# One Relu for k and q, with the copy of gatedT and its projection moved ahead, in a software-pipelined transformer block

## The chip, the cores and the metric

One core of one Trainium2 chip runs the whole block in one launch. The metric is the time of an execution on the device in microseconds (us); the median of several runs is quoted, and one further execution was taken with a profile. TensorE is PE in the profile (its weight loads are PEld), VectorE is DVE, ScalarE is ACT, GpSimd is POOL and SyncE is SP.

## The reference, cut to what matters

The block has a linear-attention half and a mixture-of-experts half. Sixteen sequences ("batches") of 256 tokens with 128 features go through:

```python
h = _layernorm(x) * (1 + ca) + sa
q = relu(h @ Wq.T); k = relu(h @ Wk.T); v = h @ Wv.T; u = silu(h @ Wu.T)
kv  = k^T v            # per head of 8 features, summed over the 256 tokens
out = srms_norm(q kv) * u
x = x + ga * (out @ Wo.T)
h = _layernorm(x) * (1 + cb) + sb
x = x + gb * one_expert_of_8(h)      # router: argmax of softmax(h @ gate_w); gelu feed-forward 128-512-128
```

The heads are 8 wide, so the kernel computes k^T v for all 128 features at once and masks it down to the heads' blocks. Everything around the change is float32.

## The kernel before

Every batch goes through the first half in steps, and the steps of different batches are interleaved by hand. Each engine runs its own instruction stream, a sequence of 24 turns (0 to 23). In turn t the code under `t.live(s)` works on batch t - s, so one turn holds one step of up to nine batches. Turns 0 to 7 are written out, turns 8 to 15 are two rounds of a loop of four turns, and 16 to 23 are written out again. An engine executes its instructions strictly in the order in which they stand in its `turn` function, and a semaphore wait in front of an instruction holds back everything behind it on that engine. The order inside the turn is the whole schedule. After the turns come 39 expert tiles, which start in turn 20.

The steps of one turn that matter here, on ScalarE in order (lines of the profile):

- `xn` (L583, two operations) normalizes batch t-2; it waits for `shift_done`, which VectorE gave at the end of the turn before (L889).
- `k_sb`, `v_sb`, `qT`, `tanh_u` (L589 to L592) take batch t-3 out of PSUM, 128x256 each; they wait for the projections of the turn before (`kvu_ready`, L1161).
- `gatedT` (L596) copies the transposed gated attention of batch t-5 out of PSUM. It waits for `gatedT_ready`, which TensorE's transposes L1176 give as the very last instructions of the turn before.
- `hT` (L600) for batch t-2, `xn2` (L605, named xn in the profile, two operations) for batch t-7, `probs`, `rows` (L614, L617), `x2` (L623), `h2T` (L627; waits for the transposes L1130 of `xn2`), `sq` and `att_sb` (L632, L633; they wait for the attention product L1155).

On TensorE, in order: transposes of `xn` (L1094); the product of k and v (L1102, waits for `v_done`); the residual and projection of batch t-5 (L1113 and L1116, the latter waits for `gatedT_done`); the first half of the k, v, u projections (L1125, waits for `hT_done` and for the readers of its PSUM bank, `silu_done` and `qT_done`); transposes of `xn2` (L1130, wait for `xn2_done`); the router's ranks (L1142 to L1146); the attention product (L1155, waits for `kv_done`); the q projection and the other half (L1160, L1161); the router's logits (L1170); the transposes of `gated` (L1176, wait for `gated_done` of VectorE).

On VectorE a chain of small operations runs the whole turn. It includes `silu_u` (L804, waits for `tanh_done`), `kv_sb` (L826), the eight links of a Newton root (L738 to L752), `place` (L862, waits for the ranks of L1146), `shift` (L889) and `gated` (L901, waits for POOL's `gain`).

Of the kernel before, what the change touches and what calls it, by code (L numbers as in the profile page):

```python
# [45 lines left out]
PAIR = 2  # L46
# [76 lines left out]
def adaln_block(nc, x, Wq, Wk, Wv, Wu, Wo, gate_w, w1, b1, w2, b2, c, wmod, out):  # L123
# [4 lines left out]
    with ctx:  # L128
        def sb(name, shape, dt=F32):
            return ctx.enter_context(nc.sbuf_tensor(name, shape, dt))  # L130

        def sem(name):
            return ctx.enter_context(nc.semaphore(name))
# [55 lines left out]
        hT = sb("hT", [P, PAIR, SEQ])  # L189
        qT = sb("qT", [P, PAIR, SEQ])  # L190
        k_sb = sb("k_sb", [P, PAIR, T, D])
        v_sb = sb("v_sb", [P, PAIR, T, D])
        tanh_u = sb("tanh_u", [P, PAIR, T, D])
        silu_u = sb("silu_u", [P, PAIR, T, D])
        kv_sb = sb("kv_sb", [P, PAIR, D])
# [32 lines left out]
        start = sb("start", [P, EXPERTS])  # L228
# [67 lines left out]
        xn_done, xnT_ready, hT_done = sem("xn_done"), sem("xnT_ready"), sem("hT_done")  # L296
        kvu_ready, qT_done = sem("kvu_ready"), sem("qT_done")
        k_done, v_done, tanh_done, silu_done = sem("k_done"), sem("v_done"), sem("tanh_done"), sem("silu_done")
        kv_ready, kv_done, att_ready, sq_done = sem("kv_ready"), sem("kv_done"), sem("att_ready"), sem("sq_done")
# [242 lines left out]
        def _(sc):  # L542
# [33 lines left out]
            def turn(t):  # L576
# [3 lines left out]
                if t.live(2):  # L580
                    b, s = t.b(2), t.slot(2)
                    for n in range(T):
                        nc.scalar.activation(xn[:, s % PAIR, n, :], x_sb[:, bass.ds(b, 1), n, :].rearrange("p o d -> p (o d)"), ACT.Identity,  # L583
                                             scale=inv[:, ip, LN1_LO + n:LN1_LO + n + 1],
                                             bias=shift[:, ip, LN1_LO + n:LN1_LO + n + 1]).then_inc(xn_done, 1)
                if t.live(3):
                    b, s = t.b(3), t.slot(3)
                    sc.wait_ge(kvu_ready, b + 1)
                    nc.scalar.activation(k_sb[:, s % PAIR, :, :], kvu_ps[:, :, 0:D], ACT.Relu).then_inc(k_done, 1)  # L589
                    nc.scalar.activation(v_sb[:, s % PAIR, :, :], kvu_ps[:, :, D:2 * D], ACT.Copy).then_inc(v_done, 1)  # L590
                    nc.scalar.activation(qT[:, s % PAIR, :].rearrange("p (n k) -> p n k", n=T), qT_ps, ACT.Relu).then_inc(qT_done, 1)
                    nc.scalar.activation(tanh_u[:, s % PAIR, :, :], kvu_ps[:, :, 2 * D:3 * D], ACT.Tanh, scale=0.5).then_inc(tanh_done, 1)  # L592
                if t.live(5):
                    b, s = t.b(5), t.slot(5)
                    sc.wait_ge(gatedT_ready, b + 1)
                    nc.scalar.activation(gatedT[:, s % PAIR, :], gatedT_ps, ACT.Copy).then_inc(gatedT_done, 1)  # L596
                if t.live(2):
                    b, s = t.b(2), t.slot(2)
                    sc.wait_ge(xnT_ready, b + 1)
                    nc.scalar.activation(hT[:, s % PAIR, :], xnT_ps, ACT.Identity, scale=modT[:, 1, bass.ds(b, 1)],  # L600
                                         bias=modT[:, 0, bass.ds(b, 1)]).then_inc(hT_done, 1)
# [428 lines left out]
        def _(pe):  # L1030
# [58 lines left out]
            def turn(t):  # L1089
                if t.live(2):  # L1090
# [4 lines left out]
                    last.then_inc(xnT_ready, 1)  # L1095
                if t.live(3):
                    b, s = t.b(3), t.slot(3)
                    pe.wait_ge(v_done, b + 1)
                    if not (isinstance(b, int) and b == 0):
                        pe.wait_ge(att_done, b)  # L1100
                    for n in range(T):
                        last = nc.tensor.matmul(kv_ps, k_sb[:, s % PAIR, n, :], v_sb[:, s % PAIR, n, :], start=(n == 0), stop=(n == T - 1))  # L1102
                    last.then_inc(kv_ready, 1)
                if t.live(5):
# [10 lines left out]
                    for n in range(T):  # L1115
                        last = nc.tensor.matmul(proj_ps[:, n * D:(n + 1) * D], gatedT[:, s % PAIR, n * P:(n + 1) * P],  # L1116
                                                wo_gate[:, bass.ds(b, 1), :].rearrange("p o d -> p (o d)"), start=False, stop=(n == T - 1))
                    last.then_inc(proj_ready, 1)
                if t.live(2):
                    b, s = t.b(2), t.slot(2)  # L1120
                    pe.wait_ge(hT_done, b + 1)
                    if not (isinstance(b, int) and b == 0):
                        pe.wait_ge(silu_done, b)
                        pe.wait_ge(qT_done, b)
                    nc.tensor.matmul(kvu_ps[:, 0, :], hT[:, s % PAIR, 0:P], wkvuT[:, :], start=True, stop=True)  # L1125
# [117 lines left out]
```

## Time and profile before

| what | value |
|---|---|
| median of 3 runs | 206.0 us (205.04 to 206.65) |
| the profiled execution | 206.41 us |
| its span in the profile | 204.7 us |
| busy share of the span | PE 85%, PEld 73%, DVE 72%, ACT 69%, POOL 54% |

The span is what the profile covers, from the first instruction to the last; 1.7 us of the profiled execution lie around it. The shares are means over very different stages: the turns fill about the first 125 us, and the expert tiles alone the rest.

### The profile page before, as it was taken

To read this page: it belongs to the slowest core of one execution; us is meant where nothing else is said; L and a number is where in the kernel's file an instruction comes from. 1 tells how busy PE (TensorE), PEld (TensorE's weight loads), DVE (VectorE), ACT (ScalarE), POOL (GpSimd) and SP (SyncE) were. 2 spreads that over 40 slices of the span, in tenths; PEclk is the share of its full clock that TensorE was granted. 3 is DMA by queue.
4 is the path that set the end of the run, shared out by engine and by line. 5 is a ranking of instruction groups with operands and counts; after the bars stand their busy time and mean duration, and the time that the engine had idled before them with its cause. 6 is when DMAs were issued, how large, how long until landed. Compare 5 with 4: busy or idle time off the path is not lost.

```text
span 204.7 us, 6233 instructions
## 1 busy us (share of the span) xinstructions
PE 174.6 (85%) x1313; PEld 148.7 (73%) x1314; DVE 146.3 (72%) x813; ACT 141.3 (69%) x461; POOL 109.6 (54%) x172
## 2 busy tenths in 40 slices
PE   0878888899999999999676889999999999999800
PEld 0644556677777777777566679799999999999700
DVE  1785799989999999899977889665646546556310
ACT  2235756899999999998687846566676766767400
POOL 8212383337665666665874667654635445445430
PEclk9999999999999999999978999999999999999975
DMA  5618487305555455522783233277666454200000
GB/s 161 192 42 225 148 290 141 88 2 182 183 180 179 142 180 180 181 81 95 245 263 100 77 116 111 74 188 196 187 173 170 140 144 115 68 25 30 15 0 0
DMA packets 22297, 27.17 MB, mean 133 GB/s; under 512 B 2727, under 2 KB 18737, under 8 KB 22272
## 3 DMA queue, kind: packets, MB, share of 16 engines
q1 hardware_dynamic: 18240, 16.75, 30.1%
q0 software_dynamic: 3744, 10.01, 13.7%
q8 instruction: 9, 0.15, 0.3%
q14 instruction: 16, 0.13, 0.3%
q10 hardware_dynamic: 288, 0.13, 0.2%
HBM read 16.85 MB, written 10.48 MB: 134 GB/s over the span
## 4 chain that ended last, share of the span: by engine, by line
PE 41%; DVE 21%; ACT 17%; issue 9%; DMA 4%; POOL 2%; DVEq 1%; SPq 1%; ACTq 0%; POOLq 0%
PE ps L1073 14%; PE ps L1085 13%; ACT xn L583 3%; PE ps L1125 3%; ACT hT L600 2%; ACT h2T L627 2%; DMA wmod_sb<-in_L_wmod_dram 2%; ACT xn L605 2%; PE ps L1059 2%; DVE err L740 2%; ACT k_sb L589 1%; PE ps L1116 1%; ACT v_sb L590 1%; DVE gated L901 1%; PE ps L1102 1%
## 5 line engine op out<-in xcount | busy, mean ns | idle before, releaser
L565 ACT ACTIVATE actT<-ps,b1T 128x128 f32<-128x128 f32 x156 | 44.7, 367 | 26.3 <-PE ps L1073 25.4
L478 POOL DMA_INDIRECT out_dram<-res,dst_no x39 | 38.7, 991 | 33.7 <-DVE res L979 23.3
L1073 PE MATMUL ps<-tT,w_tile 128*128 128x128 f32 x312 | 43.3, 281 | 0.3 <-DVE w_tile L966 0.3
L1085 PE MATMUL ps<-w_sb,actT 128*128 x312 | 41.9, 277 | 1.1 <-DVE scaled L976 0.7
L523 POOL DMA_INDIRECT row_table<-rows,row_no x32 | 32.3, 1009 | 19.7 <-POOL rows L513 9.0
L1085 PEld LDWEIGHTS ps<-w_sb,actT 128*128 128x128 f32 x312 | 37.9, 192 | 2.5 <-issue 2.4
L1073 PEld LDWEIGHTS ps<-tT,w_tile 128*128 128x128 f32 x312 | 39.3, 196 | 0.5 <-issue 0.4
L966 DVE COPY w_tile<-w_sb 128x512 f32 x36 | 15.5, 431 | 19.3 <-PE ps L1073 12.3
L488 POOL TENSOR_TENSOR gain<-silu_u,inv 128x256 f32<-128x256 f32 x16 | 10.0, 626 | 23.4 <-DVE inv L752 23.4
L583 ACT ACTIVATE xn<-x_sb,shift,inv 128x128 f32<-128x128 f32 (+1 forms) x32 | 14.0, 488 | 2.9 <-DVE shift L889 2.7
L1125 PE MATMUL ps<-wkvuT,hT 128*128 128x384 f32 x32 | 14.2, 528 | 1.5 <-ACT hT L600 1.3
L605 ACT ACTIVATE xn<-x_sb,shift,inv 128x128 f32<-128x128 f32 x32 | 14.4, 516 | 0.0
L1161 PE MATMUL ps<-wkvuT,hT 128*128 128x384 f32 x32 | 13.6, 509 | 0.0
L974 DVE TENSOR_TENSOR dst_no<-got,skip 128x1 uint32<-128x1 f32 x39 | 6.2, 160 | 10.2 <-PE ps L1087 6.0
L976 DVE SCALAR_TENSOR_TENSOR scaled<-ps,got 128x128 f32<-128x128 f32 x39 | 13.4, 343 | 0.0
L979 DVE TENSOR_TENSOR res<-scaled,got 128x128 f32<-128x128 f32 x39 | 11.6, 297 | 1.3
L1102 PE MATMUL ps<-v_sb,k_sb 128*128 128x128 f32 x64 | 11.1, 296 | 1.3 <-ACT v_sb L590 0.5
L558 ACT ACTIVATE tT<-ps 128x128 f32<-128x128 f32 x39 | 11.3, 290 | 1.2 <-PE ps L1059 1.2
L1170 PEld LDWEIGHTS ps<-ident_gate,h2T 128*128 128x128 f32 x64 | 9.6, 193 | 3.6 <-ACT h2T L627 0.7
L1102 PEld LDWEIGHTS ps<-v_sb,k_sb 128*128 128x128 f32 x64 | 8.3, 190 | 4.6 <-ACT v_sb L590 3.9
L1155 PE MATMUL ps<-kv_sb,qT 128*128 128x128 f32 x64 | 10.8, 291 | 0.8 <-DVE kv_sb L826 0.7
L1059 PE MATMUL ps<-ident_gate,got 128*128 128x128 f32 x39 | 11.0, 281 | 0.5 <-DMA got<-row_table 0.4
(184 smaller groups left out, 419.4 us busy)
## 6 DMA issues: line engine op xcount, KB each, us to landing
got<-row_table SPq DMA_DIRECT2D x39, 193.0 KB, 2.7
w_sb<-in_L_ffn_w_dram SPq DMA_DIRECT2D x16, 256.0 KB
row_table<-got POOLq DMA_DIRECT2D x4, 386.0 KB, 3.7
gateB<-mod_rows SPq DMA_DIRECT2D x4, 256.0 KB, 5.2
x_sb<-in_L_attn_x_dram SPq DMA_DIRECT2D x1, 1024.0 KB, 8.4
gate2B<-mod_rows SPq DMA_DIRECT2D x4, 256.0 KB, 5.1
out_dram<-res,dst_no POOLq DMA_INDIRECT x39
x_sb<-in_L_attn_x_dram SPq DMA_DIRECT2D x1, 512.0 KB, 4.8
```

The lines of the kernel that those rows point to most:

```text
L478: nc.gpsimd.indirect_dma_start(out=out_rows, out_offset=bass.IndirectOffsetOnAxis(ap=dst_no[:, s:s + 1], axis=0), in_=res[:, s, :], in_off ...
L523: nc.gpsimd.indirect_dma_start(out=table, out_offset=bass.IndirectOffsetOnAxis(ap=row_no[:, s, n:n + 1], axis=0), in_=rows[:, s, n, :].bit ...
L565: last = nc.scalar.activation(actT[:, s, ch * P:(ch + 1) * P], hid_ps[:, k % PAIR, ch * P:(ch + 1) * P], ACT.Gelu, bias=b1T[:, bass.ds(e * ...
L583: nc.scalar.activation(xn[:, s % PAIR, n, :], x_sb[:, bass.ds(b, 1), n, :].rearrange("p o d -> p (o d)"), ACT.Identity, scale=inv[:, ip, L ...
L605: nc.scalar.activation(xn2[:, s % PAIR, n, :], x2_sb[:, s, n, :], ACT.Identity, scale=inv[:, ip, LN2_LO + n:LN2_LO + n + 1], bias=shift[:, ...
L966: nc.vector.tensor_copy(w1_tile[:, s, :], w1_sb[:, bass.ds(e * FF, FF)]).then_inc(w1_done, 1)
L1059: nc.tensor.transpose(tT_ps, got[:, k, ROW_H:ROW_H + D], ident[:, :]).then_inc(tT_ready, 1)
L1073: last = nc.tensor.matmul(hid_ps[:, k % PAIR, ch * P:(ch + 1) * P], w1_tile[:, s, ch * P:(ch + 1) * P], tT[:, s, :], start=True, stop=True)
L1085: nc.tensor.matmul(y, actT[:, s, ch * P:(ch + 1) * P], w2_sb[:, bass.ds(e * FF + ch * D, D)], start=(ch == 0), stop=False)
L1102: last = nc.tensor.matmul(kv_ps, k_sb[:, s % PAIR, n, :], v_sb[:, s % PAIR, n, :], start=(n == 0), stop=(n == T - 1))
L1125: nc.tensor.matmul(kvu_ps[:, 0, :], hT[:, s % PAIR, 0:P], wkvuT[:, :], start=True, stop=True)
L1161: nc.tensor.matmul(kvu_ps[:, 1, :], hT[:, s % PAIR, P:2 * P], wkvuT[:, :], start=True, stop=True).then_inc(kvu_ready, 1)
```

## The change

Three edits. The Relu of k and the Relu of q become one ScalarE operation of 128x512 over both PSUM banks, written to one tile `kq_sb`; the semaphores `k_done` and `qT_done` give way to `kq_done`. ScalarE's copy of `gatedT` moves from behind `tanh_u` to a place ahead of the Relu. TensorE's residual and projection of batch t-5 move ahead of the product of k and v. The changed file is one line shorter above, so its lines are one less from there on (its L1175 is L1176 here).

```diff
-        qT = sb("qT", [P, PAIR, SEQ])
-        k_sb = sb("k_sb", [P, PAIR, T, D])
+        kq_sb = sb("kq_sb", [P, PAIR, T, 2, D])
...
+        kq_ps = ps[:, 1:3, :].rearrange("p n (j d) -> p n j d", j=4)[:, :, 0::3, :]
...
-                if t.live(3):
-                    b, s = t.b(3), t.slot(3)
-                    sc.wait_ge(kvu_ready, b + 1)
-                    nc.scalar.activation(k_sb[:, s % PAIR, :, :], kvu_ps[:, :, 0:D], ACT.Relu).then_inc(k_done, 1)
-                    nc.scalar.activation(v_sb[:, s % PAIR, :, :], kvu_ps[:, :, D:2 * D], ACT.Copy).then_inc(v_done, 1)
-                    nc.scalar.activation(qT[:, s % PAIR, :].rearrange("p (n k) -> p n k", n=T), qT_ps, ACT.Relu).then_inc(qT_done, 1)
-                    nc.scalar.activation(tanh_u[:, s % PAIR, :, :], kvu_ps[:, :, 2 * D:3 * D], ACT.Tanh, scale=0.5).then_inc(tanh_done, 1)
                 if t.live(5):
                     b, s = t.b(5), t.slot(5)
                     sc.wait_ge(gatedT_ready, b + 1)
                     nc.scalar.activation(gatedT[:, s % PAIR, :], gatedT_ps, ACT.Copy).then_inc(gatedT_done, 1)
+                if t.live(3):
+                    b, s = t.b(3), t.slot(3)
+                    sc.wait_ge(kvu_ready, b + 1)
+                    nc.scalar.activation(kq_sb[:, s % PAIR, :, :, :], kq_ps, ACT.Relu).then_inc(kq_done, 1)
+                    nc.scalar.activation(v_sb[:, s % PAIR, :, :], kvu_ps[:, :, D:2 * D], ACT.Copy).then_inc(v_done, 1)
+                    nc.scalar.activation(tanh_u[:, s % PAIR, :, :], kvu_ps[:, :, 2 * D:3 * D], ACT.Tanh, scale=0.5).then_inc(tanh_done, 1)
...
-                if t.live(3):
-                    b, s = t.b(3), t.slot(3)
-                    pe.wait_ge(v_done, b + 1)
-                    if not (isinstance(b, int) and b == 0):
-                        pe.wait_ge(att_done, b)
-                    for n in range(T):
-                        last = nc.tensor.matmul(kv_ps, k_sb[:, s % PAIR, n, :], v_sb[:, s % PAIR, n, :], start=(n == 0), stop=(n == T - 1))
-                    last.then_inc(kv_ready, 1)
                 if t.live(5):
...
                     last.then_inc(proj_ready, 1)
+                if t.live(3):
+                    b, s = t.b(3), t.slot(3)
+                    pe.wait_ge(v_done, b + 1)
+                    if not (isinstance(b, int) and b == 0):
+                        pe.wait_ge(att_done, b)
+                    for n in range(T):
+                        last = nc.tensor.matmul(kv_ps, kq_sb[:, s % PAIR, n, 0, :], v_sb[:, s % PAIR, n, :], start=(n == 0), stop=(n == T - 1))
+                    last.then_inc(kv_ready, 1)
```

ScalarE, a turn of the loop before (REGISTER_ALU and ISA are the sequencer's; `xn` stands for L583 and, two at a time, for `xn2` of L605):

```order
L583 ACTIVATE xn<-x_sb,shift,inv 128x128
L589 ACTIVATE k_sb<-ps 128x256
L590 ACTIVATE v_sb<-ps 128x256
L591 ACTIVATE qT<-ps 128x256
L592 ACTIVATE tanh_u<-ps 128x256
L595 REGISTER_ALU
L596 ACTIVATE gatedT<-ps 128x256
L600 ISA
L600 ACTIVATE hT<-ps,modT 128x256
L605 ACTIVATE xn<-x_sb,shift,inv 128x128 x2
```

The same place in the changed kernel:

```order
L583 ACTIVATE xn<-x_sb,shift,inv 128x128
L588 REGISTER_ALU
L589 ACTIVATE gatedT<-ps 128x256
L593 ACTIVATE kq_sb<-ps 128x512
L594 ACTIVATE v_sb<-ps 128x256
L595 ACTIVATE tanh_u<-ps 128x256
L599 ISA
L599 ACTIVATE hT<-ps,modT 128x256
L604 ACTIVATE xn<-x_sb,shift,inv 128x128 x2
```

The copy of `gatedT`, which stood behind four operations, is now the first behind `xn`; the Relu of k and q, `v_sb`, `tanh_u` and all that follows stand behind it.

TensorE, the end of a turn and the start of the next in the loop before (the names behind the arrow are the two operands):

```order
L1170 MATMUL ps<-ident_gate,h2T 128x136 x2
L1176 MATMUL ps<-ident_gate,gated 128x128 x2
L1092 ISA
L1094 MATMUL ps<-ident_gate,xn 128x128 x2
L1102 MATMUL ps<-v_sb,k_sb 128x128 x2
L1113 ISA
L1113 MATMUL ps<-x_sb,ident_gate 128x256
L1116 ISA
L1116 MATMUL ps<-wo_gate,gatedT 128x128 x2
L1121 REGISTER_ALU
L1125 MATMUL ps<-wkvuT,hT 128x384
```

The same place in the changed kernel:

```order
L1169 MATMUL ps<-ident_gate,h2T 128x136 x2
L1175 MATMUL ps<-ident_gate,gated 128x128 x2
L1091 ISA
L1093 MATMUL ps<-ident_gate,xn 128x128 x2
L1104 ISA
L1104 MATMUL ps<-x_sb,ident_gate 128x256
L1107 ISA
L1107 MATMUL ps<-wo_gate,gatedT 128x128 x2
L1116 MATMUL ps<-v_sb,kq_sb 128x128 x2
L1120 REGISTER_ALU
L1124 MATMUL ps<-wkvuT,hT 128x384
```

The product of k and v now stands directly ahead of the k, v, u projection. The transposes of `gated` keep their place as the last work of the turn. VectorE and POOL have the same rows in the same order as before.

## Rows read from the trace of the kernel before

**Rows 1.** Busy time by stretch: us, PE, PEld, DVE, ACT, POOL, PE clock, DMA share, GB/s

```profile
41.07:88.51 47.44, 46.72 (x334) 36.99 (x333) 44.03 (x301) 46.59 (x145) 29.82 (x54) 1.00 0.49 156
62.03:67.74 5.71, 5.66 (x39) 4.43 (x38) 5.43 (x36) 5.27 (x17) 3.43 (x7) 1.00 0.59 173
67.74:72.94 5.20, 5.10 (x37) 3.88 (x37) 4.85 (x36) 5.16 (x16) 3.43 (x7) 1.00 0.48 164
88.51:94.30 5.79, 5.73 (x42) 4.57 (x41) 5.76 (x44) 5.22 (x17) 3.54 (x7) 1.00 0.20 73
104.50:108.50 4.00, 3.79 (x22) 3.40 (x21) 2.71 (x21) 3.20 (x9) 2.32 (x5) 0.58 0.77 232
```

**Rows 2.** ACT in order of time, turn 13: start us, duration us, operation

```profile
68.53 0.36 ACT L589 ACTIVATE k_sb<-ps 128x256 f32<-128x256 f32 x1
...
69.32 0.39 ACT L592 ACTIVATE tanh_u<-ps 128x256 f32<-128x256 f32 x1
69.58 0.40 ACT L596 ACTIVATE gatedT<-ps 128x256 f32<-128x256 f32 x1
69.84 0.59 ACT L600 ACTIVATE hT<-ps,modT 128x256 f32<-128x256 f32 x1
70.29 0.90 ACT L605 ACTIVATE xn<-x_sb,shift,inv 128x128 f32<-128x128 f32 x2
...
72.94 0.88 ACT L583 ACTIVATE xn<-x_sb,shift,inv 128x128 f32 x2
```

**Rows 3.** PE in order of time, turn 13

```profile
69.21 0.71 PE L1102 MATMUL ps<-v_sb,k_sb 128*128 128x128 f32 x4
...
70.67 0.81 PE L1125 MATMUL ps<-wkvuT,hT 128*128 128x384 f32 x2
71.31 0.38 PE L1130 MATMUL ps<-ident_gate,xn 128*128 128x128 f32 x2
...
73.74 0.38 PE L1176 MATMUL ps<-ident_gate,gated 128*128 128x128 f32 x2
```

**Rows 4.** DVE in order of time, turn 13 (in brackets its idle time and what ended it)

```profile
69.74 0.42 DVE L804 SCALAR_TENSOR_TENSOR silu_u<-tanh_u,ps 128x256 f32<-128x256 f32 x1
...
71.84 0.17 DVE L862 TENSOR_TENSOR place<-ps,ends 128x16 f32<-128x16 f32 x1 [0.22 <-PE ps L1146]
```

**Rows 5.** ACT by line and form, the 128x512 copy: busy us, mean ns of one

```profile
L574 ACT ACTIVATE w_tile<-w_sb 128x512 f32 x3 | 1.9, 630 | 0.9 <-issue 0.9
```

**Rows 6.** ACT in order of time, two copies back to back ahead of the turns

```profile
8.18 0.28 ACT L550 ACTIVATE woT<-ps 128x128 f32<-128x128 f32 x1 [5.04 <-PE ps L1044]
8.35 0.27 ACT L551 ACTIVATE wqT<-ps 128x128 f32<-128x128 f32 x1
```

**Rows 7.** PE in order of time, turns 6 and 7

```profile
31.80 0.44 PE L1176 MATMUL ps<-ident_gate,gated 128*128 128x128 f32 x2 [0.99 <-DVE gated L901]
...
33.66 0.88 PE L1125 MATMUL ps<-wkvuT,hT 128*128 128x384 f32 x2
...
37.07 0.44 PE L1176 MATMUL ps<-ident_gate,gated 128*128 128x128 f32 x2 [0.98 <-DVE gated L901]
...
39.65 0.38 PE L1130 MATMUL ps<-ident_gate,xn 128*128 128x128 f32 x2
```

**Rows 8.** ACT in order of time, turns 6 and 7

```profile
32.27 0.38 ACT L596 ACTIVATE gatedT<-ps 128x256 f32<-128x256 f32 x1
...
37.54 0.38 ACT L596 ACTIVATE gatedT<-ps 128x256 f32<-128x256 f32 x1
```

**Rows 9.** PE in order of time, ends of turns 16 and 17

```profile
89.33 0.38 PE L1176 MATMUL ps<-ident_gate,gated 128*128 128x128 f32 x2
...
94.81 0.44 PE L1176 MATMUL ps<-ident_gate,gated 128*128 128x128 f32 x2
```

**Rows 10.** DVE in order of time, turns 17 and 18

```profile
90.68 0.41 DVE L804 SCALAR_TENSOR_TENSOR silu_u<-tanh_u,ps 128x256 f32<-128x256 f32 x1
...
96.11 0.41 DVE L804 SCALAR_TENSOR_TENSOR silu_u<-tanh_u,ps 128x256 f32<-128x256 f32 x1
```

More of the change, by code:

```diff
@@ L296, in adaln_block @@
         xn_done, xnT_ready, hT_done = sem("xn_done"), sem("xnT_ready"), sem("hT_done")
-        kvu_ready, qT_done = sem("kvu_ready"), sem("qT_done")
-        k_done, v_done, tanh_done, silu_done = sem("k_done"), sem("v_done"), sem("tanh_done"), sem("silu_done")
+        kvu_ready, kq_done = sem("kvu_ready"), sem("kq_done")
+        v_done, tanh_done, silu_done = sem("v_done"), sem("tanh_done"), sem("silu_done")
         kv_ready, kv_done, att_ready, sq_done = sem("kv_ready"), sem("kv_done"), sem("att_ready"), sem("sq_done")
@@ L1123, in turn @@
                         pe.wait_ge(silu_done, b)
-                        pe.wait_ge(qT_done, b)
+                        pe.wait_ge(kq_done, b)
                     nc.tensor.matmul(kvu_ps[:, 0, :], hT[:, s % PAIR, 0:P], wkvuT[:, :], start=True, stop=True)
@@ L1151, in turn @@
                     b, s = t.b(3), t.slot(3)
-                    pe.wait_ge(qT_done, b + 1)
+                    pe.wait_ge(kq_done, b + 1)
                     pe.wait_ge(kv_done, b + 1)
                     for n in range(T):
-                        last = nc.tensor.matmul(att_ps[:, n * D:(n + 1) * D], qT[:, s % PAIR, n * P:(n + 1) * P], kv_sb[:, s % PAIR, :], start=True, stop=True)
+                        last = nc.tensor.matmul(att_ps[:, n * D:(n + 1) * D], kq_sb[:, s % PAIR, n, 1, :], kv_sb[:, s % PAIR, :], start=True, stop=True)
                     last.then_inc(att_ready, 1)
```

## The prediction

> **What bounds the kernel now.** I read the stretches first. The nine turns 8 to 16 take 47.44 us, 5.27 each; in them ScalarE is busy 46.59, TensorE 46.72 and VectorE 44.03 [rows 1]. In turn 13 ScalarE works 5.16 of 5.20 us. The turns are therefore a ring in which three engines are nearly full, and the averages over the span hide it. What sets the pace has to be followed from instruction to instruction, so the order of time on each engine came next [rows 2 to 4], and then the turns at the start and the end, which look different [rows 7 to 10].
>
> Rows 2 show ScalarE in turn 13 without a gap: `k_sb` at 68.53, three more operations, `gatedT` at 69.58, that is 1.05 us for four operations of 128x256, or 0.26 each. Then `hT`, 0.45 to the next start, and the two `xn2`, which end at 70.29 + 0.90 = 71.19. TensorE starts L1130 on them at 71.31, 0.12 later [rows 3], and from there it has work back to back up to L1176, which ends at 73.74 + 0.38 = 74.12: 2.81 us. Rows 1 and 2 also tell when ScalarE would want `gatedT` if it stood first: turn 13 starts at 67.74 and `k_sb` comes 0.79 later; turn 14 starts at 72.94, so its first place behind `xn` is free at 73.73. But the data for `gatedT` are there only at 74.12. Before, this did not matter, since the copy came 1.05 us later; now everything on ScalarE stands behind it.
>
> **The change part by part.** *The merged Relu.* It removes one operation a turn. The row with the price of 128x512 is a copy at 630 ns [rows 5], against 0.36 us for `k_sb` [rows 2]: 0.27 more for 256 columns more, so nothing would be saved against another start 0.26 later. Starts back to back give more: 128x128 follows 0.17 behind 128x128 [rows 6], 128x256 takes 0.26, so 0.09 for 128 columns, and 128x512 would take 0.26 + 0.18 = 0.44. I take 0.48, in the middle; it saves 0.04 in a turn, and the bounds are 0.00 and 0.08.
>
> The Trainium skill ("ScalarE: Activation LUTs", What ACT_TABLE_LOAD costs) gives an operation with immediate scale and bias 186 ns plus 0.833 ns per element, with 93 ns of overlap back to back; an estimate from it is 306 ns for each 256-wide one and 520 for the merged one, 93 saved. The trace has 0.26 for the first, so the measurement decides; by the page the time below would be about 0.7 us less.
>
> *The copy ahead of the Relu, on ScalarE.* This is the term that decides. The copy can't start before L1176 of the turn before ends; turn 7 shows how soon after: L1176 ends at 37.07 + 0.44 = 37.51 and `gatedT` starts at 37.54 [rows 7, 8]. Behind it now stand the Relu, `v_sb`, `tanh_u`, `hT` and `xn2`; L1130 waits for `xn2`, and L1176 comes at the end of the same stream of TensorE. That closes a ring of one turn, which before was shorter by the three operations k, v, q and `tanh_u` in front of the copy. Its length: L1130 to the end of L1176 2.81; to the copy 0.03; copy 0.26; Relu 0.48; `v_sb` and `tanh_u` 0.52; `hT` 0.45; `xn2` 0.90; to L1130 0.12. Sum 5.57 us, against 5.20 in turn 13. The wait at the copy is the 0.42 above (74.12 + 0.03 - 73.73), less the 0.04 that the merge gives back.
>
> Is anything later still? TensorE in the new order: `v_sb` starts 0.77 behind L1176 and ends at 1.14, the product of k and v takes 0.71 [rows 3] and is done at 1.9; `hT` ends at 0.77 + 0.52 + 0.59 = 1.88, L1125 starts at 2.0 and takes 0.64 (70.67 to 71.31), so L1130 could start at 2.64, before the 2.76 of the ring. So the projections ahead of the product cost nothing: their 0.75 us (1.46 from L1102 to L1125, less the product's 0.71) fit into the time in which TensorE would wait for `v_sb`, and bring nothing, since L1130 waits for `xn2` anyway. VectorE: `tanh_u` ends 0.39 behind its start, 4.23 us behind L1130, and `silu_u` starts 0.03 later (69.71 to 69.74); `place` comes 0.53 behind the next L1130, at 6.10. That leaves 1.84 between them. Before it was 2.10, of which 0.22 or more was waiting [rows 4], so the work is at most 1.88. VectorE is thus as late as TensorE to within 0.04 a turn.
>
> *Steady turns.* Eight turns become 5.57. Turn 12, the first of the loop's second round, is 5.71 long already [rows 1]; I take what makes it late to run beside most of the new wait, and add 0.05: 5.76 (0.3 more if it does not). Together 8 x 5.57 + 5.76 = 50.32, 2.88 more than 47.44.
>
> *Turns 6 and 7.* Here `gated` is late, L1176 waits 0.99 and 0.98 for it, and the copy is late too, at 32.27 and 37.54 [rows 7, 8]; before, k to `tanh_u` ran during that wait. Now they come behind it: in turn 6 `hT` starts at 32.27 + 0.26 + 0.48 + 0.52 = 33.53, ends at 34.12, L1125 starts at 34.24 and not 33.66: 0.58. In turn 7 `hT` and `xn2` come 1.00 later; `xn2` ends at 37.54 + 0.26 + 1.00 + 0.45 + 0.90 = 40.15, L1130 starts at 40.27 and not 39.65: 0.62. Turn 5 I leave at nothing, as VectorE is behind there; at most it costs the same.
>
> *Turns 17 and 18.* In turn 17 VectorE is busy 5.76 of 5.79 us [rows 1] and is the bound, so what counts is how late `silu_u` comes in its chain. L1176 ends at 89.71; the copy is at 89.74, `tanh_u` at 90.74, its end at 91.13, `silu_u` at 91.16 and not 90.68: 0.48. In the next, 95.25 gives 95.28, 96.28, 96.67 and 96.70, not 96.11: 0.59 [rows 9, 10]. From turn 19 on ScalarE has no k and q; the order there is as before, and the tiles begin that much later.
>
> *Sum.* 2.88 + 0.58 + 0.62 + 0.48 + 0.59 = 5.15, less 0.1 for the merge in turns 3 and 4: 5.05. On the profiled execution, 206.41, that is 211.5. It stood 0.4 above the median, so the time is 211.1.
>
> **The rivals.** *The wait is absorbed, and the kernel is not slower.* If L1176 ended 0.4 earlier, ScalarE would find `gatedT` ready, and only the merge and the freed wait of TensorE would count: 0.04 to 0.08 in some 13 turns, 0.5 to 1.0 less, 205.3. It decides from the point at which the copy starts within 0.05 of the end of `xn`. For it: TensorE no longer stands still for `v_sb`. Against it: L1176 is tied to L1130 by 2.81 us of work without a gap, and L1130 to `xn2`, which is behind the copy.
>
> *Only the steady turns lose.* At the start and the end, VectorE and POOL may have room that I don't see, and 2.9 remain: 208.9. For it: rows 7 show TensorE idle a microsecond. Against it: the idle time is in front of the copy, not behind.
>
> *TensorE's clock falls in the turns.* From 104.50 to 108.50 the granted clock is 0.58, half speed for most of it, after turns in which TensorE had long gaps [rows 1]. With 0.4 us more of waiting in a turn it could fall earlier or again. The 2.81 of one turn would double: 2 to 3 us for each fall, 213.6. Against it: the clock stays at 1.00 in all nine turns, in which TensorE is busy 46.72 of 47.44, and a wait of 0.4 is a small part.
>
> The Trainium skill ("TensorE: Matmul & The Clock Gate", Part 1) has the gate close after idleness, which would speak for this one; that the new waits are enough no run here shows yet.
>
> **How the numbers follow.** The forecast has 0.72, with 209.8 to 212.5 of its own (VectorE's 0.04, a saving of 0.00 or 0.08, turn 5). Absorbed 0.08, steady turns alone 0.10, the clock 0.10. The range 208.6 to 213.4 takes in the second rival and most of the third. About 1% (2 us) is what a measurement can tell from no change: faster by over 1% 0.04 (the first rival with more than I can price), within 1% 0.09, slower by over 1% 0.87.
>
> **What would show it.** Right: ScalarE idle 0.3 to 0.45 ahead of `gatedT` in turns 8 to 16, ended by the transposes of `gated`; `gatedT` about 0.03 behind them; turns of 5.5 to 5.6; the Relu 0.44 to 0.52 ahead of `v_sb`; TensorE no longer waiting for `v_sb`, but for `hT` and `xn2`; the tiles 4.5 to 5.5 us later. Wrong: turns of 5.2 or less, or `gatedT` directly behind `xn`; or turns longer than 5.7 with a clock under 1.00.

## The result and the profile after

The changed kernel takes 212.7 us, median of 4 runs (211.16 to 213.42), beside 205.7 us of the kernel before on the same chip: a ratio of 1.032, 95% interval 1.028 to 1.037. The forecast was 211.1, with 208.6 to 213.4. The profiled execution took 213.04 us, 6.63 more than the one before, with a span of 211.2 us.

| stretch of the profiled execution | before | after | more | forecast |
|---|---|---|---|---|
| start of turn 6 (first `xn` of the turn) | 30.29 | 31.17 | 0.88 | -0.1 |
| turns 6 and 7 | 10.78 | 11.99 | 1.21 | 1.20 |
| turns 8 to 16 | 47.44 | 50.62 | 3.18 | 2.88 |
| start of turn 17 to `place` of turn 18 | 9.16 | 10.32 | 1.16 | 1.07 |
| the rest, and around the span | | | 0.20 | 0 |
| sum | | | 6.63 | 5.05 |

The stretches of the changed kernel, with the columns of [rows 1] (turns 8 to 16, turn 12, turn 13, and a stretch after the turns):

```profile
43.16:93.78 50.62, 49.84 (x334) 37.77 (x333) 44.97 (x301) 47.81 (x137) 29.79 (x54) 1.00 0.46 146
65.90:71.61 5.71, 5.50 (x38) 4.38 (x38) 5.44 (x35) 5.33 (x15) 3.43 (x7) 1.00 0.50 158
71.61:77.17 5.56, 5.49 (x38) 4.14 (x37) 5.02 (x36) 5.34 (x16) 3.44 (x7) 1.00 0.47 165
114.00:122.00 8.00, 5.81 (x41) 5.27 (x40) 5.86 (x43) 6.48 (x22) 4.19 (x7) 0.79 0.27 87
```

ScalarE was busy 5.16 of 5.20 us in turn 13; now it is busy 5.34 of 5.56. The clock is 1.00 through all nine turns, and falls once after them, as it did before; so the third rival has no part in the loss of these turns. Turn 12 keeps its length, 5.71, as before.

ScalarE from the copy in turn 14 on, in order of time (start us, duration us; in brackets the idle time ahead and what ended it):

```profile
77.17 0.88 ACT L583 ACTIVATE xn<-x_sb,shift,inv 128x128 f32 x2
78.22 0.38 ACT L589 ACTIVATE gatedT<-ps 128x256 f32<-128x256 f32 x1 [0.17 <-PE ps L1175]
78.50 0.59 ACT L593 ACTIVATE kq_sb<-ps 128x512 f32<-128x512 f32 x1
78.98 0.39 ACT L594 ACTIVATE v_sb<-ps 128x256 f32<-128x256 f32 x1
79.24 0.40 ACT L595 ACTIVATE tanh_u<-ps 128x256 f32<-128x256 f32 x1
79.50 0.59 ACT L599 ACTIVATE hT<-ps,modT 128x256 f32<-128x256 f32 x1
```

TensorE in the same turn: the transposes of `xn2`, the logits, the transposes of `gated`, and the transposes of `xn2` again.

```profile
75.32 0.43 PE L1129 MATMUL ps<-ident_gate,xn 128*128 128x128 f32 x2
...
77.34 0.63 PE L1169 MATMUL ps<-ident_gate,h2T 128*128 128x136 f32 x4
77.80 0.38 PE L1175 MATMUL ps<-ident_gate,gated 128*128 128x128 f32 x2
...
80.92 0.43 PE L1129 MATMUL ps<-ident_gate,xn 128*128 128x128 f32 x2
```

Read as a ring: from L1129 at 75.32 to the end of L1175 at 78.18 are 2.86; the copy starts 0.04 later; then 0.28 to the Relu, 0.48 to `v_sb`, 0.52 to `hT`, 0.45 to `xn2`, 0.90 for `xn2`, 0.07 to L1129. That is 5.60, where the forecast had 5.57 [rows 2, 3]. Relu to `v_sb` takes the 0.48 that was taken. (By the Trainium skill, "ScalarE: Activation LUTs", What ACT_TABLE_LOAD costs, 520 ns were estimated for it; the trace decides for 0.48.)

What the engines waited for in turns 8 to 16 (engine and line, releaser: us in total, times, longest):

```profile
DVE silu_u L803 <- ACT tanh_u L595: 4.1, 8, 0.8
PEld ps L1129 <- ACT xn L604: 3.8, 9, 0.4
...
PEld ps L1124 <- ACT hT L599: 2.1, 9, 0.3
ACT gatedT L589 <- PE ps L1175: 1.5, 7, 0.3
```

VectorE now waits in eight of the nine turns for `tanh_u`; before, that wait came once. This is the second path by which a late copy comes round, and it can be followed through VectorE and GpSimd. VectorE:

```profile
74.08 0.42 DVE L803 SCALAR_TENSOR_TENSOR silu_u<-tanh_u,ps 128x256 f32<-128x256 f32 x1 [0.41 <-ACT tanh_u L595]
...
75.64 0.20 DVE L751 SCALAR_TENSOR_TENSOR inv<-err,guess 128x36 f32<-128x36 f32 x1
75.89 0.18 DVE L861 TENSOR_TENSOR place<-ps,ends 128x16 f32<-128x16 f32 x1
76.10 0.48 DVE L864 TENSOR_TENSOR place<-place,onehot 128x16 f32<-128x16 f32 x1
...
77.23 0.41 DVE L900 TENSOR_TENSOR gated<-att_sb,gain 128x256 f32<-128x256 f32 x1
...
79.67 0.42 DVE L803 SCALAR_TENSOR_TENSOR silu_u<-tanh_u,ps 128x256 f32<-128x256 f32 x1 [0.46 <-ACT tanh_u L595]
```

GpSimd, the same turn:

```profile
75.92 0.63 POOL L488 TENSOR_TENSOR gain<-silu_u,inv 128x256 f32<-128x256 f32 x1 [0.95 <-DVE inv L751]
76.50 0.18 POOL L504 COPY rows<-token_no 128x2 f32 x1
76.63 0.39 POOL L512 COPY rows<-x_sb 128x256 f32<-128x256 f32 x1
76.97 0.39 POOL L513 COPY rows<-gate2B 128x256 f32 x1
```

In this second ring, from `silu_u` at 74.08 VectorE works without a pause to the end of `inv`, 75.84: 1.76. `gain` starts 0.08 later, and `gated` ends at 77.64, 1.72 after that. The transposes start 0.16 behind it and take 0.38, the copy starts 0.04 behind them, and over 0.28, 0.48 and 0.26 it comes to `tanh_u`, 0.43 before the next `silu_u`. The sum is 5.59. So two rings run through the copy, and they are equal to within 0.01 us in this turn. One goes through TensorE's stream and `xn2`, the other through `tanh_u`, the Newton root and `gated`.

The turns at the start, as in [rows 7, 8]. TensorE:

```profile
32.66 0.44 PE L1175 MATMUL ps<-ident_gate,gated 128*128 128x128 f32 x2 [0.98 <-DVE gated L900]
...
35.11 0.88 PE L1124 MATMUL ps<-wkvuT,hT 128*128 128x384 f32 x2
```

In turn 6 the copy starts at 33.13 and L1124 at 35.11, 1.98 behind it; before, L1125 came 1.39 behind it. That is the 0.58 that was worked out, to 0.01.

The first transpose of an expert tile comes at 110.58 where it came at 104.13, 6.45 later; 4.5 to 5.5 had been named as the sign.

### The profile page after: what moved, and what is told of

The parts are those of the page before. It is cut to its first block, busy times and chain, and to the rows that moved or that the text cites. A ratio compares the mean times of both kernels' runs of the same rounds, so it can differ in the third digit from the quotient of the medians.

```text
span 211.2 us, 6217 instructions
## 1 busy us (share of the span) xinstructions
PE 180.8 (86%) x1313; PEld 151.3 (72%) x1314; DVE 148.0 (70%) x813; ACT 142.1 (67%) x445; POOL 110.1 (52%) x172
## 4 chain that ended last, share of the span: by engine, by line
PE 61%; DVE 15%; ACT 8%; issue 4%; DMA 4%; POOL 2%; ACTq 1%; DVEq 1%; SPq 0%; POOLq 0%
PE ps L1072 14%; PE ps L1084 13%; PE ps L1124 6%; PE ps L1160 4%; PE ps L1116 4%; PE ps L1154 3%; PE ps L1159 3%; PE ps L1169 3%; PE ps L1175 2%; DVE gated L900 2%; PE ps L1107 2%; PE ps L1058 2%; PE ps L1104 2%; PE ps L1093 2%; DMA wmod_sb<-in_L_wmod_dram 2%
## 5 line engine op out<-in xcount | busy, mean ns | idle before, releaser
L965 DVE COPY w_tile<-w_sb 128x512 f32 x36 | 15.8, 439 | 19.5 <-PE ps L1072 11.4
L1124 PE MATMUL ps<-wkvuT,hT 128*128 128x384 f32 x32 | 15.5, 569 | 1.8 <-ACT hT L599 1.0
L583 ACT ACTIVATE xn<-x_sb,shift,inv 128x128 f32<-128x128 f32 (+1 forms) x32 | 14.0, 488 | 3.6 <-DVE shift L888 3.2
L1160 PE MATMUL ps<-wkvuT,hT 128*128 128x384 f32 x32 | 13.8, 515 | 0.0
L1116 PE MATMUL ps<-v_sb,kq_sb 128*128 128x128 f32 x64 | 11.9, 310 | 1.5 <-ACT v_sb L594 1.2
L803 DVE SCALAR_TENSOR_TENSOR silu_u<-tanh_u,ps 128x256 f32<-128x256 f32 x16 | 6.7, 421 | 9.1 <-ACT tanh_u L595 9.1
L1116 PEld LDWEIGHTS ps<-v_sb,kq_sb 128*128 128x128 f32 x64 | 8.8, 198 | 4.3 <-ACT v_sb L594 3.7
L1154 PE MATMUL ps<-kv_sb,kq_sb 128*128 128x128 f32 x64 | 11.2, 299 | 0.7 <-DVE kv_sb L825 0.7
```

Source lines behind the costliest of these rows:

```text
L965: nc.vector.tensor_copy(w1_tile[:, s, :], w1_sb[:, bass.ds(e * FF, FF)]).then_inc(w1_done, 1)
L1116: last = nc.tensor.matmul(kv_ps, kq_sb[:, s % PAIR, n, 0, :], v_sb[:, s % PAIR, n, :], start=(n == 0), stop=(n == T - 1))
L1154: last = nc.tensor.matmul(att_ps[:, n * D:(n + 1) * D], kq_sb[:, s % PAIR, n, 1, :], kv_sb[:, s % PAIR, :], start=True, stop=True)
L1160: nc.tensor.matmul(kvu_ps[:, 1, :], hT[:, s % PAIR, P:2 * P], wkvuT[:, :], start=True, stop=True).then_inc(kvu_ready, 1)
```

## The experiments

The theory: a ring of one turn through the copy, made by its place ahead of Relu, `v_sb`, `tanh_u`, `hT` and `xn2`. The rivals: the merge, the new place of the projections, or the clock. All ratios are to the kernel before on the same chip; turn lengths are from start to start of `xn`, and a length given without its turn is that of turns 13 and 14.

**The copy first, alone** (the kernel before with one edit; the copy's wait moves with it):

```diff
+                    nc.scalar.activation(gatedT[:, s % PAIR, :], gatedT_ps, ACT.Copy).then_inc(gatedT_done, 1)
                     nc.scalar.activation(k_sb[:, s % PAIR, :, :], kvu_ps[:, :, 0:D], ACT.Relu).then_inc(k_done, 1)
...
-                    nc.scalar.activation(gatedT[:, s % PAIR, :], gatedT_ps, ACT.Copy).then_inc(gatedT_done, 1)
```

> The kernel before with one edit: ScalarE copies gatedT ahead of k, v, q and tanh_u; TensorE keeps the product of k and v ahead of the projections; no merge. Theory (the ring through the copy): the loss is there with this edit alone, and more of it, because now the product also waits for a late v_sb and the projections come behind it: behind the transposes v_sb ends at 0.03 + 0.26 + 0.26 + 0.37 = 0.92, product 0.55, residual and projections 0.9, first half of the k, v, u projection 0.65, so L1130 about 3.0 to 3.1 behind the transposes instead of 2.76; turns of about 5.8, 213.5 us (211.5 to 215). Rival 1 (the projections ahead of the product are what costs): about the time before, 205 to 207. Rival 2 (the merged Relu makes v_sb late, and that costs): about the time before.

Measured: 215.44 us, ratio 1.039 (1.035 to 1.044); turns of 5.91 (turns 8 to 16: 53.37, beside 50.62 in the changed kernel). This one edit costs more in these turns than the whole change. TensorE, with the product of k and v in its old place, stands still in every turn:

```profile
70.81 0.71 PE L1102 MATMUL ps<-v_sb,k_sb 128*128 128x128 f32 x4 [0.89 <-ACT v_sb L594]
```

Not all of its loss is the ring. In turn 6 of this profile TensorE stood 0.98 for `gated` and 0.81 for `v_sb`, and then its granted clock fell; with the columns of [rows 1], turn 6 and the stretch of two matmuls in it:

```profile
31.65:39.53 7.88, 6.09 (x27) 4.46 (x26) 6.38 (x27) 3.73 (x12) 3.01 (x3) 0.78 0.57 108
36.88:38.16 1.28, 1.28 (x4) 0.67 (x3) 0.62 (x2) 0.38 (x1) 1.28 (x2) 0.50 0.00 0
```

The turn took 7.88, where the changed kernel took 5.86 at a clock of 1.00; turns 6 and 7 together took 13.13 and 11.99. That is the third rival's fall, here and not in the changed kernel.

**The merge alone** (copy and projections in their old places):

```diff
-                    nc.scalar.activation(k_sb[:, s % PAIR, :, :], kvu_ps[:, :, 0:D], ACT.Relu).then_inc(k_done, 1)
+                    nc.scalar.activation(kq_sb[:, s % PAIR, :, :, :], kq_ps, ACT.Relu).then_inc(kq_done, 1)
                     nc.scalar.activation(v_sb[:, s % PAIR, :, :], kvu_ps[:, :, D:2 * D], ACT.Copy).then_inc(v_done, 1)
-                    nc.scalar.activation(qT[:, s % PAIR, :].rearrange("p (n k) -> p n k", n=T), qT_ps, ACT.Relu).then_inc(qT_done, 1)
```

> The changed kernel with both orders put back: only the merged Relu is left (Relu of k and q, v_sb, tanh_u, then the copy of gatedT; product ahead of the projections). Theory (ring through the copy): no wait at the copy; the merge saves ScalarE 0.05 a turn, but v_sb ends 0.22 later, and TensorE, which stood waiting for v_sb before, hands that on to L1130: turns of 5.20 to 5.30, 205.5 to 207. Rival 1 (projections ahead cost): same as this. Rival 2 (the merge is what costs): turns of 5.5, 211 to 213.

Measured: 208.21 us, ratio 1.008 (1.005 to 1.011); turns of 5.38. A miss: fewer operations, and slower. ScalarE in turn 13:

```profile
69.11 0.57 ACT L589 ACTIVATE kq_sb<-ps 128x512 f32<-128x512 f32 x1
69.59 0.37 ACT L590 ACTIVATE v_sb<-ps 128x256 f32<-128x256 f32 x1
...
72.65 0.56 ACT L626 ACTIVATE h2T<-ps,modT 128x256 f32<-128x256 f32 x1 [0.28 <-PE ps L1129]
```

`v_sb` ends 0.85 behind the start of the Relu, against 0.63 before, because q's half of the Relu now stands ahead of it. The product of k and v waits for `v_sb`; residual, projection, L1124 and the transposes of `xn2` stand behind the product, and `h2T` waits for those, 0.28 here and eight times in turns 8 to 16, where before it waited once. `h2T` stands ahead of the next Relu on ScalarE, so the 0.2 come back every turn.

**The projections first, alone**:

```diff
                     last.then_inc(proj_ready, 1)
+                    for n in range(T):
+                        last = nc.tensor.matmul(kv_ps, k_sb[:, s % PAIR, n, :], v_sb[:, s % PAIR, n, :], start=(n == 0), stop=(n == T - 1))
+                    last.then_inc(kv_ready, 1)
```

> The kernel before with one edit: TensorE projects ahead of the product; ScalarE keeps k, v, q, tanh_u, gatedT. Theory (ring through the copy): the projections now wait for a copy that comes 1.8 us into the turn, and the product and L1125 stand behind them: copy ends at 2.2, projections 0.45, product 0.55, L1125 at 3.3 instead of 2.92; turns of about 5.5, 209.5 us (208 to 211), the wait being on TensorE and not on ScalarE. Rival 1 (the projections ahead are the whole loss): 212 to 213. Rival 2 (merge): 205 to 206.

Measured: 210.94 us, ratio 1.021 (1.015 to 1.027); turns of 5.79, longer than the 5.5 expected. TensorE waits for the copy, which is still behind `tanh_u`, and the product of k and v waits behind it; VectorE waits for the product (line numbers are this kernel's own; TensorE, then VectorE):

```profile
72.45 0.71 PE L1108 MATMUL ps<-wo_gate,gatedT 128*128 x4 [0.57 <-ACT gatedT L596]
```

```profile
73.64 0.29 DVE L826 TENSOR_TENSOR kv_sb<-ps,head_mask 128x128 f32<-128x128 f32 x1 [0.59 <-PE ps L1117]
```

**The changed kernel with the copy back behind `tanh_u`**:

```diff
-                    nc.scalar.activation(gatedT[:, s % PAIR, :], gatedT_ps, ACT.Copy).then_inc(gatedT_done, 1)
...
                     nc.scalar.activation(tanh_u[:, s % PAIR, :, :], kvu_ps[:, :, 2 * D:3 * D], ACT.Tanh, scale=0.5).then_inc(tanh_done, 1)
+                    nc.scalar.activation(gatedT[:, s % PAIR, :], gatedT_ps, ACT.Copy).then_inc(gatedT_done, 1)
```

> The changed kernel with one edit undone: the copy of gatedT is back behind tanh_u; the merged Relu and the projections ahead of the product stay. Theory (ring through the copy): ScalarE does not wait at the copy any more, but TensorE waits at the projections as in the run with that edit alone, a little less for the 0.05 that the merge saves: turns of about 5.45, 209 us (207.5 to 210.5); so about half of the loss comes back by this. Rival 1: nothing changes, 212.7. Rival 2: nothing changes, 212.7.

Measured: 211.79 us, ratio 1.0225 (1.019 to 1.026); turns of 5.73, where 5.45 had been expected, and not shorter than the 5.6 of the changed kernel. A miss. So "undo the copy" gives nothing back by itself: with the projections first, a late copy holds up the product of k and v, as in the run above. Taken alone this run fits the first rival as well, that the projections are the whole loss; the copy first alone, which loses without them, and the copy one operation later, where most of the loss goes while they stay, decide against it.

**The changed kernel without the merge** (copy first, projections first, k, v, q and `tanh_u` as four operations):

```diff
-                    nc.scalar.activation(kq_sb[:, s % PAIR, :, :, :], kq_ps, ACT.Relu).then_inc(kq_done, 1)
+                    nc.scalar.activation(k_sb[:, s % PAIR, :, :], kvu_ps[:, :, 0:D], ACT.Relu).then_inc(k_done, 1)
...
+                    nc.scalar.activation(qT[:, s % PAIR, :].rearrange("p (n k) -> p n k", n=T), qT_ps, ACT.Relu).then_inc(qT_done, 1)
```

> The changed kernel without the merge: both orders moved, k, v, q and tanh_u four operations again. Theory (ring through the copy): the ring holds k, v, q, tanh_u as 4 x 0.26 instead of 0.48 + 0.52, so 0.05 more a turn: turns of 5.60 to 5.65, 0.5 to 1 us over the changed kernel. Rival 2 (the merge is what costs): turns of 5.2 to 5.3, 206 to 207.5.

Measured: 212.45 us, ratio 1.030 (1.025 to 1.035); turns of 5.62 and 5.65, turns 8 to 16 in 51.08. So the merge inside the change is worth 0.46 us over nine turns, 0.05 each, which only the turns show and not the time, and the two orders make the loss. Beside the copy alone (5.91), the projections first bring 0.28 a turn.

**The copy one operation later** (behind the merged Relu, ahead of `v_sb`; the rest as changed):

```diff
-                    nc.scalar.activation(gatedT[:, s % PAIR, :], gatedT_ps, ACT.Copy).then_inc(gatedT_done, 1)
                     nc.scalar.activation(kq_sb[:, s % PAIR, :, :, :], kq_ps, ACT.Relu).then_inc(kq_done, 1)
+                    nc.scalar.activation(gatedT[:, s % PAIR, :], gatedT_ps, ACT.Copy).then_inc(gatedT_done, 1)
```

> The changed kernel with the copy of gatedT one operation later: the merged Relu, then the copy, then v_sb and tanh_u; TensorE's order as changed. Theory (ring through the copy): the Relu's 0.48 us fill the wait of 0.42 and leave the ring, so the copy starts at 1.27 us of the turn when its data are there at 1.2; turns of 5.15 to 5.25, and only turns 6 and 7 lose, where the data come later: 0 to 1 us over the kernel before, some 5.5 under the changed one. Rival 1 (the projections ahead of the product): 5.5 us over the kernel before still. Rival 2 (the merge makes v_sb late): v_sb is as late as in the changed kernel, so 5 us over still.

Measured: 208.67 us, ratio 1.011 (1.006 to 1.016); turns of 5.30, turns 8 to 16 in 48.05 (5.52 in turn 10, 5.72 in turn 12, 5.12 in turn 16). One place later takes the Relu's 0.48 out of both rings, and about 4 of the 7 us are back. It stays 2.6 us over the kernel before, where 0 to 1 was expected; in the profile the nine turns account for 0.6 of that, and a start as late as that of the changed kernel (turn 6 at 31.44, before 30.29) for 1.15. The copy no longer waits:

```profile
75.66 0.57 ACT L589 ACTIVATE kq_sb<-ps 128x512 f32<-128x512 f32 x1
76.14 0.37 ACT L593 ACTIVATE gatedT<-ps 128x256 f32<-128x256 f32 x1
```

**The transposes of `gated` ahead of the logits** (the changed kernel; TensorE's logits, 0.46, out of the first ring):

```diff
+                        last = nc.tensor.transpose(gatedT_ps[:, n * P:(n + 1) * P], gated[:, s % PAIR, n, :], ident[:, :])
...
                         last = nc.tensor.matmul(both_ps[:, n, :], h2T[:, s % PAIR, n * P:(n + 1) * P], ident_gate[:, :], start=True, stop=True)
...
-                        last = nc.tensor.transpose(gatedT_ps[:, n * P:(n + 1) * P], gated[:, s % PAIR, n, :], ident[:, :])
```

> The changed kernel with one edit: TensorE transposes gated ahead of the router's logits instead of behind them (with a wait for h2T, since both lie in one PSUM bank). This shortens the ring where it passes TensorE and touches nothing on ScalarE. Theory (ring through the copy): the logits' 0.46 us leave the ring, but gated itself is ready only 0.2 us before the transposes began, so 0.2 a turn comes back: turns of 5.35 to 5.45 instead of 5.55, 1.5 to 2 us under the changed kernel. Rival 1 (the projections ahead of the product cost on TensorE): nothing changes. Rival 2 (merge): nothing changes. If ScalarE alone were the bound: nothing changes.

Measured: 214.25 us, ratio 1.038 (1.032 to 1.044); turns of 5.61. A miss, and the run that showed the second ring: the first one is 0.46 shorter here, and the turns are not. The transposes now wait for `gated` alone:

```profile
76.62 0.41 PE L1167 MATMUL ps<-ident_gate,gated 128*128 128x128 f32 x2 [0.29 <-DVE gated L900]
```

The edit also made a branch of its own: the logits now stand behind the transposes, and VectorE's `top` waits for them, as in turn 13:

```profile
72.04 0.17 DVE L779 TENSOR_REDUCE top<-ps 128x2 f32<-128x16 f32 x1 [0.36 <-PE ps L1177]
```

`silu_u` follows at 72.91, 0.87 later without a pause, and 0.03 behind the end of `tanh_u`. So from `gated` to `silu_u` two ways are equally late here, over the copy and over the logits; the rest of the ring, from `silu_u` to `gated`, is common to both. Behind the turns the granted clock falls twice in this profile (0.54 from 105.0 to 108.7 us and 0.51 from 112.0 to 115.5), in the first of the changed kernel once, and in its second not at all. Kernels within 2 us of each other are therefore better told apart by the nine turns (here 50.47) than by the time.

**What sets the end of `gated`?** Three kernels on top of the last one: `gated` two operations earlier on VectorE; `att_sb` ahead of `sq` on ScalarE (TensorE's waits for the pair go to `sq`, now the later one); and both.

```diff
+                    nc.vector.tensor_tensor(gated[:, s4 % PAIR, :, :].rearrange("p t d -> p (t d)"), att_sb[:, s4 % PAIR, :],
...
                     nc.vector.bn_stats(st2[:, 1, :], x2_sb[:, s5, 1, :]).then_inc(ln2_step, 1)
...
                         nc.vector.tensor_reduce(row_no[:, s8, :], place1[:, :, :], AX.X, ALU.add).then_inc(row_no_done, 1)
...
-                    nc.vector.tensor_tensor(gated[:, s4 % PAIR, :, :].rearrange("p t d -> p (t d)"), att_sb[:, s4 % PAIR, :],
```

> The changed kernel with the transposes of `gated` ahead of the logits (as the run before, whose turns were 5.61 us), and on VectorE `gated` two operations earlier in its turn, ahead of the second half of the statistics of x2 and of `row_no` (0.27 us of work). What it needs on ScalarE, `att_sb`, stays. Theory A: the ring that is left runs over ScalarE alone, from the copy of gatedT through Relu, v, tanh, hT, xn2, probs, rows, x2, h2T, sq and att_sb to `gated`, the transposes and the copy again. `gated` then has at most the 0.06 to 0.13 us to win by which it starts behind the end of `att_sb`: turns of 5.50 to 5.58. Theory B: the ring runs over VectorE's own chain (ranks, `place`, `shift`, `row_no`, `gated`): turns of 5.30 to 5.40.

```diff
+                    nc.scalar.activation(att_sb[:, s % PAIR, :], att_ps, ACT.Copy).then_inc(att_done, 1)
                     nc.scalar.activation(sq[:, s % PAIR, :, :].rearrange("p h k -> p (h k)"), att_ps, ACT.Square).then_inc(sq_done, 1)
-                    nc.scalar.activation(att_sb[:, s % PAIR, :], att_ps, ACT.Copy).then_inc(att_done, 1)
```

> The changed kernel with the transposes of `gated` ahead of the logits, and on ScalarE `att_sb` ahead of `sq`, so that `att_sb` ends 0.28 us earlier; VectorE's order stays. Theory A (ScalarE's chain up to `att_sb`): turns of 5.33 to 5.40. Theory B (VectorE's own chain up to `gated`): unchanged, 5.55 to 5.65. If both chains are late to within 0.1, as `gated` starts 0.07 behind the one before it on VectorE and 0.13 behind att_sb: unchanged too, and only both edits together win.

The third has both edits.

> Both edits: `att_sb` ahead of `sq` on ScalarE, `gated` two operations earlier on VectorE, the transposes ahead of the logits. By either theory, and if both chains bind, `gated` starts 0.25 to 0.28 us earlier and the turns are 5.30 to 5.38 (8 to 16: 48.0 to 49.0 us), the wait at the copy under 0.2. If the turns stay at 5.6, none of the chains through `gated` is the ring, and `xn2` or the router is. Time 2.0 to 2.5 us under the changed kernel with the transposes early alone.

Measured: 213.31, 213.29 and 213.12 us (ratios 1.035, 1.035 and 1.0345, the last with 1.028 to 1.041); turns of 5.60 in all three, turns 8 to 16 in 50.83, 50.45 and 51.07. Both theories fell, and so did "both together". (In the two with `gated` earlier turn 12 took 6.33 and 6.31 where it took 5.72: TensorE stood 0.65 us ahead of L1124 in the first, and the profile shows no cause.) The reason stands in the rows of GpSimd and VectorE. With `gated` earlier (the first of the three), VectorE in turns 9 and 13:

```profile
52.77 0.41 DVE L894 TENSOR_TENSOR gated<-att_sb,gain 128x256 f32<-128x256 f32 x1
...
75.87 0.68 DVE L894 TENSOR_TENSOR gated<-att_sb,gain 128x256 f32<-128x256 f32 x1
```

and GpSimd in the same turns:

```profile
52.77 0.67 POOL L513 COPY rows<-gate2B 128x256 f32 x1
...
75.87 0.39 POOL L513 COPY rows<-gate2B 128x256 f32 x1
```

In turn 13 `gated` starts earlier and takes 0.68 instead of 0.41; it ends at 76.55, 0.29 behind the end of GpSimd's copy. In the changed kernel it ended 0.28 behind the same copy (77.64 and 77.36 above). In turn 9 `gated` came in first: it took 0.41, and the copy took 0.67 in place of 0.39. The two do not run side by side; whichever starts first holds up the other by 0.27. That is what the Trainium skill says ("SBUF — State Buffer", Who interferes with whom): a VectorE instruction with two inputs in SBUF and a GpSimd instruction that reads SBUF contend, and the later one stands until the other is done. In the one turn in which `gated` was first, `silu_u` came back after 5.34 us, where turns 13 and 14 of that run have 5.60:

```profile
49.89 0.42 DVE L803 SCALAR_TENSOR_TENSOR silu_u<-tanh_u,ps 128x256 f32<-128x256 f32 x1
...
55.23 0.42 DVE L803 SCALAR_TENSOR_TENSOR silu_u<-tanh_u,ps 128x256 f32<-128x256 f32 x1
```

So the second ring goes through GpSimd: `inv`, `gain`, its copies, and `gated`. A kernel with GpSimd's copies in another place was not tried.

**The copy behind `tanh_u`, with only the residual ahead of the product**: merged Relu, then residual, product of k and v, projection.

```diff
                     nc.tensor.matmul(proj_ps, ident[:, :], x_sb[:, bass.ds(b, 1), :, :].rearrange("p o t d -> p (o t d)"), start=True, stop=False)
-                    pe.wait_ge(gatedT_done, b + 1)
...
                     last.then_inc(kv_ready, 1)
+                    pe.wait_ge(gatedT_done, b + 1)
```

> The changed kernel with the copy of gatedT back behind tanh_u and, on TensorE, only the residual (which waits for nothing of ScalarE) ahead of the product of k and v; the projection proper comes behind the product. Theory (every wait is set by where the copy of gatedT and v_sb end): the residual fills TensorE's wait for v_sb, no product waits for the copy, L1130 waits for xn2 alone; the merge's 0.05 a turn is kept: turns of 5.15 to 5.20, 0.3 to 0.8 us under the kernel before. If the merge's late v_sb (turns of 5.38 with the merge alone) is not cured by that, turns of 5.3 or more.

Measured: 206.08 us, ratio 0.9986 (0.9956 to 1.0016); turns of 5.13 to 5.16, turns 8 to 16 in 47.09:

```profile
41.08:88.17 47.09, 46.97 (x334) 37.20 (x333) 43.93 (x301) 46.24 (x137) 29.83 (x54) 1.00 0.52 157
```

It keeps the merge, moves onto TensorE's wait for `v_sb` only work that needs nothing new, and leaves the copy late. Its nine turns are 0.35 us under those of the kernel before, the only ones that are; its time doesn't tell that from no change.

**The changed kernel once more**, for its start:

> The changed kernel itself once more, for the part of its start that hangs on TensorE's clock. If the time at which the granted clock first rises to 1.0 goes with the execution and not with the edits, it lies at 15.5 to 17.5 or at 20.5 to 21.5 us, and turn 4 begins at 19.7 to 20.0 or at 20.4 to 21.0 accordingly; turns 8 to 16 take 50.4 to 50.8 us either way. If it goes with the edits: 20.5 to 21.5 again.

Measured: 212.8 us, ratio 1.033 (1.0245 to 1.041); turn 4 begins at 20.91, and turns 8 to 16 take 50.59. So the late start came again. It shows in turn 3, in the matmuls of L1124 and L1154. In the first profile of the changed kernel:

```profile
17.47 1.49 PE L1124 MATMUL ps<-wkvuT,hT 128*128 128x384 f32 x2
18.75 1.06 PE L1154 MATMUL ps<-kv_sb,kq_sb 128*128 128x128 f32 x4
```

and in the run with `att_sb` first, which has the same order up to there:

```profile
17.15 0.88 PE L1124 MATMUL ps<-wkvuT,hT 128*128 128x384 f32 x2
18.28 0.68 PE L1154 MATMUL ps<-kv_sb,kq_sb 128*128 128x128 f32 x4 [0.25 <-DVE kv_sb L825]
```

The same instructions take 1.49 and 0.88 us. What a granted clock of 0.50 makes of them shows in turn 6 of the copy first alone, whose stretch from 36.88 on is above:

```profile
36.88 1.49 PE L1125 MATMUL ps<-wkvuT,hT 128*128 128x384 f32 x2
```

So the late start is TensorE's clock at its lower level for longer. That is read from the durations; the trace records the clock only from its first stretch at full speed on, which begins at 20.84 us in the first of the two profiles and at 15.27 in the second, and the clock column gives 1.00 for what lies ahead of it. Of the fourteen profiles, nine begin turn 4 at 19.5 to 20.0 and have that first record at 15.3 to 17.3 (the kernel before among them), and five begin it at 20.4 to 21.0 and have it at 20.7 to 21.5: the changed kernel twice, and the kernels with the copy first alone, the copy back, and the copy second. Six kernels with the changed kernel's order up to there had it early, and the copy first alone, which up to there has the order of the kernel before, had it late, so the order in these turns doesn't decide it. Whether it goes with the kernel or with the execution stays open.

## Why the prediction was right, and where its steps were not

- **The ring** held: 5.57 forecast, 5.60 in the trace of turn 14. Turns 11 and 13 to 16 average 5.54, turns 8 to 10 take 5.72, 5.65 and 5.81. The nine turns cost 3.18 where 2.88 stood; more than the 0.3 between lies in turns 8 to 10, which take 17.18 where 3 x 5.57 = 16.71 was counted; why these three are longer stays open. (The prediction calls what stood in front of the copy three operations; they are four.)
- **The wait at the copy** was mis-sized: 0.38 forecast, 0.17 in turn 14, and 0.16 to 0.35 in the seven of nine turns that show one. The other part sits one operation earlier: `xn` starts 0.45 behind the start of `att_sb` (76.72 to 77.17), where before it was 0.27 (72.67 to 72.94). It comes 0.14 behind the end of VectorE's `shift` (77.03), which is late by the same ring. A ring's slack shows in more than one place; its length is what counts.
- **VectorE "as late as TensorE to within 0.04 a turn"** held in size (5.59 and 5.60), but was got from `place`, and the path was not seen: it goes over `inv`, GpSimd's `gain` and copies, and `gated`. GpSimd, 54% busy over the span, stood in no term of the sum.
- **"The projections ahead of the product cost nothing ... and bring nothing"** failed on both sides. Alone they cost 0.59 a turn, 2.1% of the time; with the copy first they bring 0.28 a turn (5.91 against 5.62 and 5.65), since without them the product of k and v waits 0.89 for `v_sb`, and L1129 is behind it. The ring with the old order is longer than the one that was summed.
- **The merge** "saves 0.04 in a turn": 0.05 inside the change. Alone it costs 0.18 a turn, as it puts q's half ahead of `v_sb`. The forecast looked at the engine's time and not at who waits for `v_sb`; here the copy's wait hid that.
- **Turns 6 and 7**: 0.58 and 0.62 forecast, 0.58 and 0.64 measured; **turns 17 and 18**: 0.48 and 0.59 forecast, 1.16 together measured.
- **The start** failed: "less 0.1 for the merge in turns 3 and 4" became 0.88 more at turn 6. Turn 5 was rightly left at nothing (6.04 and 6.05). Turns 3 and 4 alone took 1.01 more; in turn 3 L1124 and L1154 still ran at the slower pace and before did not. TensorE's clock at the start stood in no term of the sum, and it is the largest error, 0.98 of 1.58. The merge was not what failed there: in the six profiles with the merged Relu and an early start turn 6 begins at 29.89 to 30.36, 30.14 on average, beside 30.29 before. How many of the timed executions started late is not known.
- **The rivals**: the copy waits, so nothing was absorbed; the turns at the start and end lost too; the clock fell once after the turns, as before. The third rival's place, the steady turns, was wrong, though the clock did cost something in turn 3. A fall among the turns came only in the copy first alone, in turn 6.

## What to carry to other kernels

In a software-pipelined turn on engines that execute in order, an operation's place is the length of a ring: before an operation that waits for the last work of the previous turn is moved to the front, add up everything from it round to that work, through every engine that can close the circle, GpSimd too. Moves on two engines belong together: here each of them alone was worse than, or nearly as bad as, both, so undoing one tells little. And fewer operations on a full engine can lose if the merged one stands ahead of a result that another engine is waiting for.

## What the runs showed that was not expected

A VectorE multiplication of 128x256 and a GpSimd copy of 128x256 lengthened each other by 0.27 to 0.28 us when they met, 0.41 to 0.68 for the one or 0.39 to 0.67 for the other, by which came first. The small product L864 (128x16) ends within 0.04 us of the end of GpSimd's `gain`: 76.58 behind 76.55 in the changed kernel, with a duration of 0.48. In the kernel before (L865 there, turn 13) it was 72.36 behind 72.32, with 0.31. Both operations of VectorE are late by GpSimd's time, and the view of waits names neither, since no semaphore is involved. For L864 that is read from these ends; no run moved it apart from `gain`.
